# The gate's logits from split tokens and weights, in place of fp32 products, in a GNN and mixture-of-experts kernel

## The edit

The gate's weights are split into `wg_hi` (a ScalarE copy of 128x256, ahead of the rounding of the first expert weights) and `wg_lo` (a VectorE subtraction of the same size, ahead of the first expert weights' low part). The logits are made of three fp32r products each (high by high, high by low, low by high) into the same accumulator. The fp32 copy of the transposed tokens, one VectorE instruction of 128x512 for each chunk, is gone, and the logits wait for the tokens' low part in its place. Two small tiles are added ahead of others in SBUF, which moves the offsets of the later ones.

```diff
+        wg_hi = sb("wg_hi", [P, DC, EX], F32R)
+        wg_lo = sb("wg_lo", [P, DC, EX], F32R)
...
-        tokT = nc.alloc_sbuf_tensor_at("tokT", [P, DC, N], F32, offset=tokT_at)
...
             u_high(2)
             u_high(3)
+            act.wait_ge(ld_wg, 48)
+            act.activation(wg_hi[:, :, :], wg_sb[:, :, :], ACT.Copy).then_inc(wg_split, 1)
             fw1_high(0, 0, True)
...
             transposed(pa[:, 1, EX:EX + FS * HB], fb1_nat[:, :], FS * HB)
+            pe.wait_ge(wg_split, 2)
             for n in range(NC):
-                pe.wait_ge(tokT_ready, n + 1)
+                pe.wait_ge(tokT_lo_ready, n + 1)
                 for k in range(DC):
-                    last = pe.matmul(pa[:, n, 0:EX], tokT[:, k, n * P:(n + 1) * P], wg_sb[:, k, :], start=k == 0, stop=k == DC - 1)
+                    for a, b in ((tokT_hi, wg_hi), (tokT_hi, wg_lo), (tokT_lo, wg_hi)):
+                        last = pe.matmul(pa[:, n, 0:EX], a[:, k, n * P:(n + 1) * P], b[:, k, :],
+                                         start=k == 0 and a is tokT_hi and b is wg_hi, stop=k == DC - 1 and a is tokT_lo)
             last.then_inc(logits_ps, 1)
...
                 last = dve.tensor_tensor(x2[:, c, :], x2[:, c, :], beta1_rows[:, :], ALU.add)
+            dve.wait_ge(wg_split, 1)
+            dve.tensor_tensor(wg_lo[:, :, :], wg_sb[:, :, :], wg_hi[:, :, :].bitcast(F32), ALU.subtract).then_inc(wg_split, 1)
             fw1_low(0, 0)
...
                 dve.wait_ge(tokT_hi_ready, c + 1)
                 chunk = pc[:, c, :].rearrange("p (k n) -> p k n", n=P)
-                dve.tensor_copy(tokT[:, :, c * P:(c + 1) * P], chunk).then_inc(tokT_ready, 1)
                 dve.tensor_tensor(tokT_lo[:, :, c * P:(c + 1) * P], chunk, tokT_hi[:, :, c * P:(c + 1) * P].bitcast(F32),
                                   ALU.subtract).then_inc(tokT_lo_ready, 1)
```

More of the change, by code:

```diff
@@ L310, in gnn_ffn_stack @@
             "u_ps", "u_pre", "u_exp", "u_cap", "u_ln", "u_r", "u_ready", "u_hi", "u_lo", "out4_ps"))
-        chunk_var, chunk_rstd, tok_ready, tokT_ps, tokT_hi_ready, tokT_ready, tokT_lo_ready = map(sem, (
-            "chunk_var", "chunk_rstd", "tok_ready", "tokT_ps", "tokT_hi_ready", "tokT_ready", "tokT_lo_ready"))
+        chunk_var, chunk_rstd, tok_ready, tokT_ps, tokT_hi_ready, wg_split, tokT_lo_ready = map(sem, (
+            "chunk_var", "chunk_rstd", "tok_ready", "tokT_ps", "tokT_hi_ready", "wg_split", "tokT_lo_ready"))
         logits_ps, neg_max, exp_sum, gates_ready, gatesT_ps, gatesT_ready = map(sem, (
```

## What the kernel has to compute

```python
def _L1_ffn_ref(x, Wg, bg, W1, b1, W2, b2, gamma, beta):
    probs = jax.nn.softmax(x @ Wg + bg, axis=-1)          # x 256x512, Wg 512x64
    topk_vals, topk_idx = jax.lax.top_k(probs, 2)
    sparse_w = jnp.sum(jax.nn.one_hot(topk_idx, 64) * topk_vals[..., None], axis=-2)
    h = jax.nn.relu(jnp.einsum('bsd,edh->bseh', x, W1) + b1)
    expert_out = jnp.einsum('bseh,ehd->bsed', h, W2) + b2
    out = jnp.einsum('bse,bsed->bsd', sparse_w, expert_out) + x
    return _layernorm(out) * gamma + beta
x = x + _L1_ffn_ref(_layernorm(x)[None], ...)[0]
```

## Baseline

| what | value |
|---|---|
| time, median of 3 runs (lowest to highest) | 542.12 us (539.66 to 544.48) |
| the profiled execution's own time | 539.39 us |
| its span in the trace | 537.6 us |
| granted TensorE clock, share of full speed | 0.997 |
| TensorE matmul busy | 507.3 us, 94% |
| TensorE weight load busy | 422.3 us, 79% |
| VectorE busy | 431.5 us, 80% |
| ScalarE busy | 405.5 us, 75% |

### One profiled run, no edit

One profiled execution on the slowest core, in us unless ns is written; L12 is line 12 of the kernel. 1 busy time (PEld: TensorE's weight loads), 2 busy tenths in 40 slices (PEclk: granted clock), 3 DMA queues, 4 the chain that ended last, 5 costly groups with the idle time before them and its releaser, 6 DMA issues.

```text
span 537.6 us, 7479 instructions
## 1 busy us (share of the span) xinstructions
PE 507.3 (94%) x2738; PEld 422.3 (79%) x2738; DVE 431.5 (80%) x659; ACT 405.5 (75%) x466; POOL 182.0 (34%) x165
## 2 busy tenths in 40 slices
PE   4989987989999999999999999999899889999995
PEld 3656766878888888888888888888787678988983
DVE  7867547897988988988988998898887886776555
ACT  6789647798899898998998998989886615664640
POOL 2042377664265365465365356100000013101001
PEclk9999999999999999999999999999999999999998
DMA  8940165542252242242243242206006816997401
GB/s 227 310 94 1 40 184 173 161 148 77 80 158 63 93 156 64 92 156 78 81 152 86 81 144 84 74 1 247 8 0 195 282 61 173 306 307 232 117 1 39
DMA packets 38911, 67.62 MB, mean 126 GB/s; under 512 B 11508, under 2 KB 19992, under 8 KB 38888
## 3 DMA queue, kind: packets, MB, share of 16 engines
q0 software_dynamic: 10912, 35.73, 22.6%
q1 hardware_dynamic: 27976, 31.58, 18.8%
HBM read 65.65 MB, written 1.64 MB: 125 GB/s over the span
## 4 chain that ended last, share of the span: by engine, by line
PE 79%; DVE 10%; ACT 8%; issue 1%; DMA 0%; POOL 0%; DVEq 0%; SPq 0%
PE pc L1012 28%; PE pg L1024 9%; PE pg L1198 8%; PE pb L993 5%; PE pa L993 4%; PE pb L1184 3%; PE pa L1184 3%; PE pb L979 2%; PE pa L979 2%; PE pc L1184 2%; PE pa L877 2%; ACT oh_d L530 1%; DVE t L1414 1%; PE pa L953 1%; PE pb L1076 1%
## 5 line engine op out<-in xcount | busy, mean ns | idle before, releaser
L461 POOL DMA_INDIRECT edge_rows<-xs_rows,idx_rows x60 | 85.7, 1428 | 112.4 <-PE pa L993 89.3
L1012 PE MATMUL pc<-w_hi,h_hi 128*128 128x512 f32 x232 | 91.8, 396 | 3.0 <-DVE h_lo L1434 1.5
L1012 PE MATMUL pc<-w_hi,h_lo 128*128 128x512 f32 x232 | 90.4, 390 | 0.0
L1012 PE MATMUL pc<-w_lo,h_hi 128*128 128x512 f32 x232 | 90.3, 389 | 0.0
L629 ACT ACTIVATE t<-t 128x1024 f32<-128x1024 f32 x62 | 65.6, 1058 | 14.3 <-DVE t L1408 13.4
L461 POOL DMA_INDIRECT edge_rows<-xd_rows,idx_rows x60 | 64.4, 1073 | 19.5 <-issue 17.7
L631 ACT ACTIVATE t<-t 128x1024 f32<-128x1024 f32 x62 | 65.8, 1061 | 2.0
L1012 PEld LDWEIGHTS pc<-w_hi,h_hi 128*128 128x128 f32 x232 | 43.6, 188 | 12.1 <-issue 3.6
L1012 PEld LDWEIGHTS pc<-w_hi,h_lo 128*128 128x128 f32 x232 | 43.6, 188 | 9.2
L1012 PEld LDWEIGHTS pc<-w_lo,h_hi 128*128 128x128 f32 x232 | 43.6, 188 | 8.6
L1414 DVE SCALAR_TENSOR_TENSOR t<-t,pre 128x1024 f32<-128x1024 f32 x30 | 36.6, 1220 | 14.7 <-ACT t L631 14.7
(11 more groups left out here) (346 smaller groups left out, 1241.7 us busy)
## 6 DMA issues: line engine op xcount, KB each, us to landing
fw_raw<-in_L_ffn_W_dram SPq DMA_DIRECT2D x16, 1024.0 KB, 11.0
w_sb<-in_L_gnn_W_dram SPq DMA_DIRECT2D x2, 2048.0 KB, 9.9
gate_of<-gate_rows POOLq DMA_DIRECT2D x16, 256.0 KB, 6.8
ea_raw<-in_edge_attr_dram SPq DMA_DIRECT2D x8, 128.0 KB, 4.4
w_sb<-in_L_gnn_weight_dram SPq DMA_DIRECT2D x1, 1024.0 KB, 7.3
w_raw<-in_L_gnn_W_dram SPq DMA_DIRECT2D x1, 1024.0 KB, 8.4
w_sb<-in_L_gnn_W_dram SPq DMA_DIRECT2D x1, 1024.0 KB, 10.6
edge_rows<-xs_rows,idx_rows POOLq DMA_INDIRECT x60, 3.9
```

Of the source, the lines that this page charges most:

```text
L461: pool.indirect_dma_start(edge_rows[:, s % 2, which, t, :], None, (xs_rows, xd_rows)[which][:, :], bass.IndirectOffsetOnAxis(idx_rows[:, w ...
L1012: last = pe.matmul(dest[:, j, :], a[:, parity, k, at], b[:, k, :], start=n == 0, stop=n == 3 * DC - 1)
```

## Timing with the edit

The kernel needs nearly the same time, 0.46% more.

| what | before | after |
|---|---|---|
| time, median of 20 executions each (lowest to highest) | 539.68 us (539.35 to 544.48) | 543.38 us (541.48 to 546.58) |
| ratio, 95% interval | | 1.0046 (1.0027 to 1.0066) |
| the profiled execution: its time, span, granted clock | 539.39, 537.6 us, 0.997 | 544.91, 543.1 us, 0.985 |

A forecast was written before the change was run, and what follows sets the result against it. TensorE was taken to bound everything from the logits on, VectorE and ScalarE the path before; +0.3 us for the splits and +0.8 us for the products gave +1.1 us, 543.2 us, range 540.5 to 545.5 us, with 0.93 for within 1%.

The forecast's parts named there:

- Where the change acts: From the logits on TensorE bounds the path, with 1.7 us of waits; delay of the first hidden product moves the end about equally.
- The first chunk's logits: At the token split, fp32 copy and low part take equally long, 0.69 and 0.68 us, so these logits wait as before.
- The splits: Ahead of the normalisation: the ScalarE copy lengthens VectorE's wait, the VectorE subtraction fits into that wait; +0.3 us.
- The products: At the logits: 24 split products at 0.12 us each take 2.9 us against 2.1 us for fp32; +0.8 us.
- the sum: The gate-weight splits' +0.3 us and the logit products' +0.8 us together: +1.1 us, giving 543.2 us.
- that the clock stays: At the logits and first hidden product: the +1.1 us included no clock drop, named only in the slower case.
- the way to 549 us: Slower by over 1%, chance 0.04: logit products without overlap, and thinner logit work lowering TensorE's clock over the first hidden product.
- the +4.5 us of the products: At the logits, in the slower case: each 64-column split product takes its whole 275 ns or more, no overlap.

## Review

### Why the prediction was right or wrong

**The main cause of the measured outcome.** Behind a thin stretch of TensorE work, the 24 small split products let its clock fall to half more often than the fp32 logits did. In the profiled execution the granted clock went from 1.00 to 0.50 six products into the logits and came back 6.8 us later, inside the first hidden group. That stage took 3.8 us longer than before, while at full clock the same products took only about 0.5 us more than the fp32 ones (2.59 us with the gaps ahead filled, against 2.11): some 3.2 us are the clock. Filling TensorE's gaps just ahead of the logits with six otherwise useless 512-column products held the clock at 1.00 and brought the mean of the changed kernel from 543.67 to 541.00 us. The kernel before gained less by the same fillers, from 541.46 us (64 executions) to 540.33. So of the 2.2 us between the two means without fillers, 0.7 us are left with them, which is the added work, and 1.5 us went when the gaps were filled, which is the clock that falls more often. From the scatter of the four sets of times, these 1.5 us are an estimate good to some 0.5 us. The 3.2 us are the price of a fall against an execution without one; in all likelihood the kernel before pays it too in some of its executions, as fp32 logits behind the same splits did in the one traced.

**Direction: right.** I forecast a slightly slower kernel, +1.1 us, within 1%. It was slower by 0.46% (interval 0.27 to 0.66%).

**The time: right only by the choice of the base.** I forecast 543.2 us and the median was 543.38. But I had added 1.1 us to 542.12, the median of three executions; over 20 the median before was 539.68. The three, 539.66, 542.12 and 544.48 us, were one from each of three groups, and the page showed 539.39. By means, the step was 2.7 us over the 20 executions of each, and 2.2 us against all 64 of the kernel before, not 1.1. That the forecast met the median is luck: the base was too high by about as much as the step was too small.

**Where the change acts: right.** I said that whatever delays the first hidden product moves the end by as much, because TensorE bounds everything after the logits. Its only waits there are the same 1.7 us before and after, so what the logits lost arrived at the end in full. The first chunk's logits, which I had waiting no longer than before, started 0.07 us later behind the work ahead of them.

**The splits, forecast at +0.3 us: the first half right, no cost at the end.** I said that ScalarE's and VectorE's splits of the gate's weights push the normalisation of the tokens back by 0.3 us. The low part of the first expert weights did start 0.31 us later in relation to the work before it (from the start of VectorE's last pair of `uT_lo` subtractions it is 2.37 us before and 2.68 after). But one step on, VectorE no longer waited 0.48 us for GpSimd's first reciprocal root, and the first transposes of the tokens came as early as before (12.80 us after the same pair before, 12.75 after). With the splits made and the logits in fp32, the lowest group of times was 539.3 to 539.8 us, that of the kernel before.

**The products, forecast at +0.8 us: right in mechanism, a little too large.** I gave each 64-column fp32r product the 0.12 us of an fp32 record. It was 0.111 us: 24 of them took 2.59 us with the gaps filled, and the fp32 ones took 1.85 us there, +0.74 us; from the unfilled kernel before, where the fp32 logits also wait between the two chunks and take 2.11 us, it is +0.5 us. The whole full-clock price of the change is read from the lowest groups with the gaps filled: 540.0 to 540.6 us against 539.5 to 539.8, means 540.21 and 539.64, +0.6 us where the sum said +1.1.

**The step that failed: that the clock stays.** The sum used the full-clock pace for the logits and, without saying so, for the first hidden group. In the trace of the changed kernel the clock was at 0.50 for 6.8 us, over 18 of the 24 products and the first part of that group, and it cost some 3.2 us. The fall stood in the prediction only as a part of the way to 549 us. There some 2 us are left for it beside the +4.5 us of the products and the 0.3 us of the splits, with no row behind them, and it was tied to products that do not overlap, which did not happen: they overlapped at either clock. The size of a fall could have been had from the hidden group alone, 5.8 us at full clock. The page before, with a clock of 0.997, gave no warning, because it is of one of the 28 of 64 executions in the lowest group, and has no fall at this place. The scatter of the three times, 4.8 us for a program of one core, was the warning, and I read it as noise.

**Why the clock fell.** Three runs separate it. Splits made but fp32 products: five of ten executions in the lowest group, as 28 of 64 of the kernel before are, and a trace of an upper one shows the same fall, 6.6 us long. So the splits are not the cause, and fp32 logits were already at the edge. Only 16 of the 24 split products, as many as the fp32 records: none of ten in the lowest group. So it is not the count or the length. All 24, but with 256 columns in place of 64: six of ten in the lowest group, a median of 540.23 us, and a fall of 3.35 us instead of 6.8 in the trace that has one. The 64-column fp32r products are what goes with long times in nearly all executions instead of some: seventeen of the twenty lie at 542.8 us or above, at a mean clock of 0.981 to 0.989, where the lowest group of the kernel before has 0.992 or more. They come right behind 3.0 us in which TensorE is busy for only 1.7 us. In all four traces with a fall at the logits, of the changed kernel and of these three, it came within 1.1 us of the first logit product, so this stretch has its part in every one, and with it filled no execution of either kernel was above 542.1 us.

**What stays open.** The three executions of the changed kernel at 541.5 to 542.0 us are 1.5 us above the lowest group with fillers; their mean clock of 0.995 or 0.996 leaves room for a short fall at the logits or for one between 30 and 40 us, but no trace of one of them was taken. The same holds for the upper executions with the gaps filled, 541.3 to 542.1 us: the 1.6 to 1.7 us by which work before the logits was late in the three traces whose clock was 0.83 between 30 and 40 us would fit them. What those 64-column products change is read from groups of times of ten and twenty executions, with one trace of each kernel. In which executions the clock falls is not shown either. The Trainium skill, "TensorE: Matmul & The Clock Gate" (Part 1), says that the window of the chip's activity monitor is free-running and doesn't reset at the kernel's start, so that one kernel changes its clock at different places from run to run. The groups of times of one unchanged program agree with that, but no run here moved the kernel against such a window.

### What to carry to other kernels

Small matmuls on the critical path can cost twice: by their pace, and by what they do to the clock of the work right behind them. Where small products follow a stretch of waits, look at the granted clock in that stretch in more than one execution, and keep the array streaming through the gaps ahead of them; here six fillers in idle time were worth 2.7 us by the means in the changed kernel and 1.1 us in the kernel before. When the few times given scatter by much more than one group does (0.7 us here, against 4.8 us for the three), look for groups before a difference is added to a median: the profiled execution belongs to one group, and the base has to come from the same one.

### What the runs showed that I had not expected

- A fall of the clock came with no long idle time: the longest gap of TensorE in that stretch was 0.81 us.
- How soon the clock came back went with what ran at the low clock: after 6.6 to 6.9 us with 64-column products in it (three traces), after 3.35 us with 256-column products (one trace).
- A fall need not cost time; where it comes decides. In the changed kernel with the gaps filled, the clock was 0.83 from 80 to 90 us, and the first transposes of the tokens came at 433.8 us, 434.1 in the kernel before without any fall. In three other traces it was 0.83 from 30 to 40 us as well, and they came at 435.7 to 435.8 us.
- A wait went away with small added work; why is not shown. VectorE's wait of 0.48 us for GpSimd's first reciprocal root is in both traces without the splits and in none of the five with them, though the instructions on either side of it are the same.
